# Chunked cross-attention on one core: transfers in paced halves, and scores and attention of two steps in a row

### What does this kernel compute?

```python
def proj(t, W, b):                       # t is the context for q, k and v alike
    t = t.transpose(0, 2, 1) @ W.T + b
    return t.reshape(N, nc, CHUNK, H, Dh)
scores = jnp.einsum('bnqhd,bnkhd->bnhqk', qh, kh) * scale
scores = scores + jnp.where(km[:, :, None, None, :] > 0, 0.0, NEG)
attn = jax.nn.softmax(scores, axis=-1)
out = jnp.einsum('bnhqk,bnkhd->bnqhd', attn, vh).reshape(N, T, C)
out = (out @ W_out.T + b_out).transpose(0, 2, 1) * masks
out = out + x
mu, var = mean(out, axis=2), mean(square(out - mu), axis=2)
return (out - mu) * jax.lax.rsqrt(var + EPS)
```

### Which lines change?

Loads and stores of 512 KB are made as two of 256 KB. SyncE's issues wait for points in TensorE's step: the first half of the context, the mask and the first half of x for the scores; the second halves and the first half of a store for the q or k projection; the second half of a store for the v or output projection. x is loaded two steps later, so no longer in the same step as the context. On TensorE, scores of two steps are made at the start of an even step, in all columns of the two banks and with one mask matmul per quarter for both; attention of two steps (those of lag 5 and 4) is made at the start of an odd step. Transposes and projections stay in each step.

```diff
         def x_load_of(at):
-            return at.item(7, 4, UB, UNITS)
+            return at.item(9, 4, UB, UNITS)
...
-        def s_rows():
-
-            return s_bank[:, :].rearrange("p (b x) -> p b x", b=2)[:, :, 0:UNIT // 2] \
+        def s_rows(r):
+
+            cols = slice(UNIT // 2 * (r % 2), UNIT // 2 * (r % 2) + UNIT // 2)
+            return s_bank[:, :].rearrange("p (b x) -> p b x", b=2)[:, :, cols] \
...
-            def load_context(at):
+            def load_context(at, g):
                 v = ctx_load_of(at)
-                sp.dma_start(ctx_raw[v % 2][:, :, :], ctx_v[at.b + v // UB, :, :, tokens(v)]) \
+                sp.dma_start(ctx_raw[v % 2][:, g, :], ctx_v[at.b + v // UB, :, g, tokens(v)]) \
...
+                def store(g):
+                    n, v = bv
+                    wait(sp, at, out_done, UB * G, n * UB * G + v * G + g + 1)
+                    sp.dma_start(out_v[at.b + n, :, :, tokens(v)].rearrange("g p t -> p g t")[:, g, :],
+                                 out_tiles[v][:, g, :]).then_inc(stored[v], 16)
+
+                if r is not None:
+
+                    wait(sp, at, scored, SB, r + 1)
                 if v_ctx is not None:
 
-                    waits.append((ctx_lo_done, UB * G, (v_ctx - 1) * G, 1))
-                if v_mask is not None:
-
-                    waits.append((y_masked, UB * G, (v_mask - MASKS + 1) * G, 1))
-                if v_x is not None:
-
-                    waits.append((z_done, UB * G, (v_x - 1) * G, 1))
-                wait_all(sp, at, waits, registers)
-                if v_ctx is not None and not first_unit(at, v_ctx):
-                    load_context(at)
+                    wait(sp, at, ctx_lo_done, UB * G, (v_ctx - 1) * G)
+                    load_context(at, 0)
                 if v_mask is not None:
                     v = v_mask
                     row = masks[at.b + v // UB, :, tokens(v)]
+
+                    wait(sp, at, y_masked, UB * G, (v - MASKS + 1) * G)
                     sp.dma_start(mask[v % MASKS][:, :], row.to_broadcast([P, UNIT])) \
                       .then_inc(mask_loaded[v % MASKS], 16)
                 if v_x is not None:
                     v = v_x
-                    sp.dma_start(x_sb[v % 2][:, :, :], x_v[at.b + v // UB, :, :, tokens(v)]) \
+
+                    wait(sp, at, z_done, UB * G, (v - 1) * G)
+                    sp.dma_start(x_sb[v % 2][:, 0, :], x_v[at.b + v // UB, :, 0, tokens(v)]) \
                       .then_inc(x_loaded[v % 2], 16)
-                bv = out_of(at, 1)
+                if j is not None:
+
+                    wait(sp, at, qk_proj, SB, j + 1)
+                if v_ctx is not None:
+                    load_context(at, 1)
+                if v_x is not None:
+                    v = v_x
+                    sp.dma_start(x_sb[v % 2][:, 1, :], x_v[at.b + v // UB, :, 1, tokens(v)]) \
+                      .then_inc(x_loaded[v % 2], 16)
                 if bv is not None:
-                    n, v = bv
-
-                    wait(sp, at, out_done, UB * G, n * UB * G + (v + 1) * G)
-                    sp.dma_start(out_v[at.b + n, :, :, tokens(v)].rearrange("g p t -> p g t"), out_tiles[v]) \
-                      .then_inc(stored[v], 16)
+                    store(0)
+                if w is not None:
+
+                    wait(sp, at, v_proj, SB // 2, w + 1)
+                elif y is not None:
+                    wait(sp, at, y_proj, UB * G, y + 1)
+                if bv is not None:
+                    store(1)
...
             def step(at):
                 r = scores_of(at)
-                if r is not None:
+                if r is not None and r % 2 == 0:
...
-                        dst = half_of(s_bank, side)[up:up + 64, 0:UNIT // 2].rearrange("p (g c k) -> p g c k", g=G, c=2)
+                        dst = half_of(s_bank, side)[up:up + 64, :].rearrange("p (s g c k) -> p s g c k", s=2, g=G, c=2)
...
-                        cols = masked[v % 2][rows, q * STEP:(q + 1) * STEP]
-                        nc.tensor.matmul(dst.rearrange("p g c k -> p g (c k)"), neg_w[rows, :],
-                                         cols.unsqueeze(1).to_broadcast([QUARTER, G, STEP]),
+                        cols = masked[v % 2][rows, q * STEP:(q + 2) * STEP].rearrange("p (s t) -> p s t", s=2)
+                        nc.tensor.matmul(dst.rearrange("p s g c k -> p s g (c k)"), neg_w[rows, :],
+                                         cols.unsqueeze(2).to_broadcast([QUARTER, 2, G, STEP]),
                                          start=True, stop=False, skip_group_check=True, tile_position=place)
-                    for g in range(G):
-                        for c in range(2):
-                            chunk = slice((2 * q + c) * CHUNK, (2 * q + c + 1) * CHUNK)
+                    for c in range(4):
+                        chunk = slice((2 * q + c) * CHUNK, (2 * q + c + 1) * CHUNK)
+                        for g in range(G):
                             for k, (a, b) in enumerate(((HI, HI), (HI, LO), (LO, HI))):
                                 for quarter in range(4):
...
-                    ins.then_inc(scored, 1)
-                r = scores_of(at, 4)
-                if r is not None:
+                    ins.then_inc(scored, 2)
+                for r in (scores_of(at, 5), scores_of(at, 4)) if at.i % 2 else ():
+                    if r is None:
+                        continue
```

More of the change, by code:

```diff
@@ L340, in _ @@
                 if k == 0:
-                    load_context(At(0, FIRST))
+                    for g in range(G):
+                        load_context(At(0, FIRST), g)
             sp.dma_start(b_in_col[:, :], b_in.rearrange("(t p) -> p t", p=P)).then_inc(b_loaded, 16)
             sp.dma_start(b_out_col[:, :], b_out.rearrange("(t p) -> p t", p=P)).then_inc(b_loaded, 16)
-            registers = [sp.alloc_register(f"wait{k}") for k in range(5)]
             def step(at):
-                waits = []
-                v_ctx, v_mask, v_x = ctx_load_of(at), mask_load_of(at), x_load_of(at)
-                if v_ctx is not None:
-                    waits.append((ctx_lo_done, UB * G, (v_ctx - 1) * G, 1))
-                if v_mask is not None:
-                    waits.append((y_masked, UB * G, (v_mask - MASKS + 1) * G, 1))
-                if v_x is not None:
-                    waits.append((z_done, UB * G, (v_x - 1) * G, 1))
-                wait_all(sp, at, waits, registers)
-                if v_ctx is not None and not first_unit(at, v_ctx):
-                    load_context(at)
+                v_ctx, v_mask, v_x, bv = ctx_load_of(at), mask_load_of(at), x_load_of(at), out_of(at, 1)
+                if v_ctx is not None and first_unit(at, v_ctx):
+                    v_ctx = None
+                r, j = scores_of(at), qk_of(at)
+                w, y = v_of(at), y_of(at)
+                def store(g):
[5 more added lines that the diff above has]
+                    wait(sp, at, scored, SB, r + 1)
+                if v_ctx is not None:
+                    wait(sp, at, ctx_lo_done, UB * G, (v_ctx - 1) * G)
+                    load_context(at, 0)
                 if v_mask is not None:
@@ L367, in step @@
                     v = v_x
-                    sp.dma_start(x_sb[v % 2][:, :, :], x_v[at.b + v // UB, :, :, tokens(v)]) \
+                    wait(sp, at, z_done, UB * G, (v - 1) * G)
+                    sp.dma_start(x_sb[v % 2][:, 0, :], x_v[at.b + v // UB, :, 0, tokens(v)]) \
                       .then_inc(x_loaded[v % 2], 16)
-                bv = out_of(at, 1)
-                if bv is not None:
-                    n, v = bv
-                    wait(sp, at, out_done, UB * G, n * UB * G + (v + 1) * G)
-                    sp.dma_start(out_v[at.b + n, :, :, tokens(v)].rearrange("g p t -> p g t"), out_tiles[v]) \
-                      .then_inc(stored[v], 16)
+                if j is not None:
[6 more added lines that the diff above has]
+                      .then_inc(x_loaded[v % 2], 16)
+                if bv is not None:
+                    store(0)
[5 more added lines that the diff above has]
+                    store(1)
             all_steps(sp, step)
             for s in stored:
-                sp.wait_ge(s, 16 * N + 16)
+                sp.wait_ge(s, 32 * N + 32)
         @block.gpsimd
@@ L398, in step @@
                     if g == 0:
-                        wait(pool, at, x_loaded[v % 2], UB // 2, v // 2 + 1, 16)
+                        wait(pool, at, x_loaded[v % 2], UB // 2, v // 2 + 1, 32)
                     wait(pool, at, out_done, UB * G, y - 2 * UB * G + 1)
@@ L446, in _ @@
             for s in stored:
-                act.sem_inc(s, 16)
+                act.sem_inc(s, 32)
             def split_context(at):
                 v = ctx_split_of(at)
-                wait(act, at, ctx_loaded[v % 2], UB // 2, v // 2 + 1, 16)
+                wait(act, at, ctx_loaded[v % 2], UB // 2, v // 2 + 1, 32)
```

(16 more changed lines are left out.)

### What did one profiled run look like?

One profiled execution on the slowest core, in us unless ns is written; L12 is line 12 of the kernel. 1 busy time (PEld: TensorE's weight loads), 2 busy tenths in 40 slices (PEclk: granted clock), 3 DMA queues, 4 the chain that ended last, 5 costly groups with the idle time before them and its releaser, 6 DMA issues.

```text
span 1189.9 us, 68067 instructions
## 1 busy us (share of the span) xinstructions
PE 1116.5 (94%) x30488; PEld 741.1 (62%) x30488; DVE 1028.4 (86%) x1906; ACT 852.8 (72%) x1482; POOL 887.2 (75%) x840
## 2 busy tenths in 40 slices
PE   7999999999999989999999899999999989899983
PEld 4666666666666666666666566666666656566651
DVE  4989989998998989889889898888988879888993
ACT  5766776777778677776777767767776767767764
POOL 3777877877787777767778777777768767787773
PEclk9999999999999999999999999999999999999997
DMA  4222142324315324242233223233242332423213
GB/s 125 82 84 92 63 148 91 115 96 128 119 56 162 87 88 127 68 142 92 83 127 109 101 92 125 86 127 105 70 145 82 110 105 70 147 85 105 92 57 143
DMA packets 63875, 122.87 MB, mean 103 GB/s; under 512 B 5216, under 2 KB 6240, under 8 KB 63584
## 3 DMA queue, kind: packets, MB, share of 16 engines
q1 hardware_dynamic: 63584, 118.51, 30.6%
HBM read 84.94 MB, written 33.55 MB: 100 GB/s over the span
## 4 chain that ended last, share of the span: by engine, by line
PE 92%; issue 4%; DVE 1%; ACT 1%; POOL 1%; DMA 0%; ACTq 0%; SPq 0%; DVEq 0%; POOLq 0%
PE ring_bank L671 41%; PE ring_bank L789 14%; PE t_bank L744 13%; PE o_bank L730 10%; PE s_bank L707 8%; PE s_bank L698 5%; DMA w_rows<-in_L_xattn_W_in_dram 0%; POOL z_sb L401 0%; DVE probs L586 0%; ACT w_t L529 0%; DVE row_max L573 0%; DVE y_sb L610 0%; DVE row_sum L579 0%; ACT w_rows L529 0%; DVE q_sb L566 0%
## 5 line engine op out<-in xcount | busy, mean ns | idle before, releaser
L441 POOL TENSOR_TENSOR probs<-probs,row_inv 128x512 f32<-128x512 f32 x256 | 273.6, 1069 | 112.1 <-DVE row_inv L593 111.8
L486 ACT ACTIVATE pt_hi<-t_bank 128x512 f16<-128x512 f32 x256 | 154.0, 601 | 240.9 <-PE t_bank L744 240.8
L573 DVE TENSOR_REDUCE row_max<-s_bank 128x8 f32<-128x512 f32 x256 | 176.0, 687 | 62.3 <-PE s_bank L707 61.5
L407 POOL TENSOR_TENSOR v_sb<-v_whole,v_sb 128x512 f16<-128x512 f32 x128 | 148.2, 1158 | 94.3 <-ACT v_whole L480 94.3
L598 DVE TENSOR_TENSOR pt_lo<-t_bank,pt_hi 128x512 f16<-128x512 f32 x256 | 167.2, 653 | 37.2 <-ACT pt_hi L486 36.9
L433 POOL TENSOR_TENSOR ctx_lo<-ctx_raw,ctx_hi 128x512 f16<-128x512 f32 x127 | 145.4, 1166 | 61.5 <-ACT ctx_hi L454 61.5
L401 POOL TENSOR_TENSOR z_sb<-y_sb,x_sb 128x512 f32<-128x512 f32 x128 | 162.8, 1272 | 19.9 <-DVE y_sb L610 19.9
L586 DVE TENSOR_TENSOR probs<-s_bank,row_max 128x512 f32<-128x512 f32 x256 | 174.4, 681 | 0.0
L579 DVE TENSOR_REDUCE row_sum<-probs 128x8 f32<-128x512 f32 x256 | 173.1, 676 | 0.0
L744 PE MATMUL t_bank<-ident,probs 128*128 128x128 f32 x1024 | 168.8, 288 | 4.1 <-issue 3.8
L518 ACT ACTIVATE probs<-probs 128x512 f32<-128x512 f32 x256 | 162.7, 636 | 2.7 <-DVE probs L586 2.7
(11 more groups left out here) (62 smaller groups left out, 2185.7 us busy)
## 6 DMA issues: line engine op xcount, KB each, us to landing
ctx_raw<-in_ctx_dram SPq DMA_DIRECT2D x64, 512.0 KB, 4.9
x_sb<-in_x_dram SPq DMA_DIRECT2D x64, 512.0 KB, 5.7
mask<-in_mask_Bx1x_ff_dram SPq DMA_DIRECT2D x64, 256.0 KB, 5.7
out_dram<-w_rows SPq DMA_DIRECT2D x32, 512.0 KB, 3.1
out_dram<-w_t SPq DMA_DIRECT2D x32, 512.0 KB, 3.2
w_rows<-in_L_xattn_W_in_dram SPq DMA_DIRECT2D x3, 256.0 KB, 5.5
w_rows<-in_L_xattn_W_out_dram SPq DMA_DIRECT2D x1, 256.0 KB, 6.2
b_in_col<-in_L_xattn_b_in_dram SPq DMA_DIRECT2D x1, 3.0 KB, 5.1
```

Source lines behind the costliest of these rows:

```text
L441: pool.tensor_tensor(p3, p3, inv, ALU.mult).then_inc(normed, 1)
L573: dve.tensor_reduce(by_row(row_max[r % 2]), s_rows(), AX.X, ALU.max).then_inc(max_done, 1)
```

### How long did it take before?

| | before |
|---|---|
| time, median of three (lowest to highest) | 1190.73 us (1181.45 to 1190.78) |
| the profiled execution: its own time, its span | 1191.74 us, 1189.9 us |
| TensorE busy | 1116.5 us, 94% |
| VectorE, ScalarE, GpSimd busy | 86%, 72%, 75% |
| granted TensorE clock | 0.990 |
| chain that ended last, by engine | PE 92%, issue 4%, DVE 1%, ACT 1%, POOL 1% |
| chain, by line of TensorE | projections L671 41% and L789 14%, transposes L744 13%, attention L730 10%, scores L707 8%, mask L698 5% |
| transfers of data | 118.51 MB, 30.6% of 16 DMA engines' span |
| transfers of instructions | 241 packets, 3.95 MB, 1.3% |
| median from issue to landing | context (512 KB) 4.9 us, x (512 KB) 5.7 us, mask (256 KB) 5.7 us, output (512 KB) 3.1 and 3.2 us |

### What was expected?

The prediction took TensorE to bound the kernel, busy 94% of the span. From 1190.7 us it took 25 us of stalls and 6 us of mask start-up, giving about 1160 us, range 1140 to 1186.

### Faster or slower?

The kernel now needs 5.1% less time.

The new kernel takes 1129.23 us (median of four, 1127.5 to 1130.24) beside 1190.76 us of the kernel before: a ratio of 0.9492, with a 95% interval of 0.9435 to 0.9549.

A forecast was written before the change was run, and what follows sets the result against it.

The forecast's parts named there:

- the stalls called issue: TensorE's unexplained idle time in attention and scores (25.4 and 12.0 us), read as instruction fetches queued behind 1.25 MB data bursts.
- about 25 of 37.4 us would go: TensorE's waits before attention and scores: spreading context, mask and x in halves was to remove about 25 us.
- pairing saves 6 us: Mask matmul on TensorE's chain: doubling it saves start-up, 0.05 us of a pair's 0.46, 128 x 0.05 = 6 us.
- pairing brings attention nothing: TensorE from scores to attention: no gap shows there, so pairing was to bring nothing.
- the runs of small matmuls stay as long as they were: TensorE's instruction bursts: still some 100 small matmuls, so the gain from stalls rests on the transfers alone.
- The rival for no change: Stalls come from the instruction bursts, not the data; only 6 us go, 1185 us; chance 0.15 of within 1%.
- The rival for slower: VectorE's row maxima begin 0.6 us later per pair and can't catch up: 77 us lost, 1237 us; chance 0.08.
- The sum: Whole kernel: 1190.7 less 25 us of stalls and 6 us from mask pairing, about 1160 us.

### Why was the prediction right in its direction and wrong in its size?

The main cause is the transfers. Before the change SyncE issued the context, x and the mask, 1.25 MB, within 3 us; the 16 KB transfers that bring TensorE's instructions came late behind this data, and TensorE stood still, nearly always in its runs of small matmuls: 38 times and for 39.3 us between 60 and 1060 us, of which 33 times and 37.5 us behind such a burst. With the transfers changed alone, TensorE's order left as it was, the kernel took 1146.98 us in place of 1190.5, and 4 such stalls of 1.7 us in all were left. With the order changed alone it took 1170.87 us, and 30 stalls of 34.8 us in all stayed.

Below, a pair is two steps, from the first mask matmul of an even step to that of the next even step; 113 pairs in the middle of the kernel are looked at, and held-up time is what they take beyond 113 undisturbed pairs.

- **That the stalls called issue, in which the profile shows nothing that TensorE waits for, were instruction fetches behind data: right, and shown.** All 38 stalls end 1.18 to 1.63 us after an instruction transfer has landed, and these transfers started 6.88 us (median) after the one before, where 4.27 is the median of all. In the kernel before 43 of 210 instruction transfers started more than 6 us after the one before; with the transfers of data changed alone 4 of 219 did. By what way the data hold the fetch back was not tried.
- **That about 25 of 37.4 us would go, the waits before attention and scores that the profile calls issue: mis-sized, and the larger part of the miss.** The 113 middle pairs lost 42.4 us of 48.9 us of held-up time. I took only the waits before attention and scores, and then two thirds of them without a row that gave that share; they fell from 37.4 to 2.6 us. Spreading left almost nothing: with whole 512 KB transfers, spread and paced, 7 stalls of 5.7 us in all were left, with halves 4 of 1.7 us. The held-up time is also larger than these waits say: twice in the kernel before the projections behind a stall ran slow, and transposes and projections waited for "issue", too (us in total, times, longest):

```profile
PE t_bank L744 <- issue: 3.8, 2, 2.1
PE ring_bank L671 <- issue: 0.6, 1, 0.6
```

- **That pairing saves 6 us, the start-up of a mask matmul at 0.05 us: mis-sized.** A pair of steps went from 8.56 to 8.40 us, 128 x 0.16 = 20 us, and with the order changed alone the kernel gained 19.6 us. On the chain the mask lost 0.12 us a pair, since two masks of 0.23 us became one of 0.34.
- **That pairing brings attention nothing, as no gap shows between scores and attention: wrong in part.** Two runs of attention at 0.48 us became one of 0.90, while the scores took 0.03 us longer. With attention put back to one step at a time the undisturbed pair took 8.45 us in place of 8.40, so this is worth 0.05 us a pair. Why one run is shorter than two was not tried.
- **That the runs of small matmuls stay as long as they were, so that everything rests on the transfers: right.** It matters more than the prediction knew. With attention alone put back to one step at a time, 148 small matmuls stood in a row where it had been 100 at most, and the kernel took 1179.9 us with the new transfers in place, with 31 stalls of 32.4 us in all. Its instruction transfers were late more often, too (27 of 209 more than 6 us after the one before, 9 of 219 in the new kernel), so how much the length alone does is open.
- **The rival for no change, stalls that come from the runs of small matmuls whatever the data do: it fell.** With the runs as they were and the transfers changed alone, 4 of 38 stalls were left.
- **The rival for slower, VectorE late for a pair's scores: it did not happen.** VectorE is busier (474.43 of 500 us from 500 to 1000 us, as the row below shows), yet between 70 and 1065 us TensorE has no wait for it, so nothing of the 77 us that this rival would have cost shows.

A stretch of the new kernel (us from the start: length, busy us and instructions of TensorE, its weight loads, VectorE, ScalarE and GpSimd, granted clock, DMA share, GB/s):

```profile
500.00:1000.00 500.00, 498.07 (x13856) 328.49 (x13843) 474.43 (x872) 390.12 (x682) 407.29 (x383) 1.00 0.36 113
```

TensorE is busy for 498.07 of these 500 us: in the middle of the kernel hardly any standing is left to take.

- **The sum.** 42.4 us of held-up time and 18.1 us of shorter pairs in the 113 middle pairs make 60.5 of the span's 61.4 us. The prediction had 25 and 6. Of the 48.9 us before, 39.2 are stalls; in the other 10 us matmuls took longer than in an undisturbed pair (scores 3.2, attention 2.9, projections 2.9, transposes 1.0 us). Two slow projections, 2.5 us longer together, ran at a lower granted clock (0.66 on average from 512 to 517 us, 0.72 from 966 to 972 us); why the other matmuls took longer is not shown.

### What carries over to other kernels?

Where TensorE's idle time is called issue and falls into long runs of small matmuls, look at the transfers of the instruction queue: if the stalls end a nearly fixed time after a late one, keep data out of their way by waits that hold the loads and stores apart. Moving x two steps later in the program alone was not enough here (1173.6 us, from 1191.1), since x still went out some 2 us behind the context in 30 of 56 loads; halving the transfers in the same burst hardly counted (1180.9 us, from 1190.5). Keep projections between the runs: here a row of 148 small matmuls came with stalls again (1179.9 us). When the cause of such a wait is found, expect a large part of the held-up time back (42.4 of 48.9 us here), and measure it from the length of the periods rather than from one row of waits.

### What did the runs show of the hardware that was not expected?

- After a stall TensorE went on 1.18 to 1.63 us after the late 16 KB instruction transfer had landed, in all 38 stalls of the kernel before; the transfer itself took 0.99 us (median).
- A stall can cost more than its length: after 1.68 us of standing in the kernel with the order changed alone, the granted clock averaged 0.66 over a stretch of 5 us, and twelve projection matmuls in it took 4.08 in place of 2.59 us.
- The Trainium skill, "DMA: Bandwidth & Descriptors", section "Queues, rings and completion order", says that a DMA engine takes turns between its queues and drains a whole packet, typically some 9 to 17 descriptors and at most 64, before it switches. A transfer of 2 KB, one row of data in the profile, took 84 ns (median) in the kernel before; if it is one descriptor, a typical packet of that page is an estimated 0.8 to 1.4 us and the largest 5.4 us. In the kernel before an instruction transfer behind one burst of context, x and mask started 7.04 us after the one before, 2.8 us more than the median of 4.27: more than one typical turn, less than the largest. The runs do not show where in between it waited.
